# Pairing the reciprocal and gate product of two expert units in a two-layer mixture-of-experts tower

## What was changed

For an even unit VectorE waits for the deviations of this unit and of the next, and makes the reciprocals of both and their products with the gates in one operation each, 8 columns wide instead of 4. The odd unit makes neither and waits for no deviation of its own. The coefficients get four places instead of two, and two semaphores make way for VectorE's own step semaphore. The four large operations of each unit, and all other engines, are as they were.

```diff
-        coef = sb("coef", [P, 2, HT])
+        coef = sb("coef", [P, 4, HT])
...
-        inv_rdy = sem("inv_rdy")
-        cf_rdy = sem("cf_rdy")
...
             def weigh(u):
                 e, hf, k = u % E0, u // E0, u % 2
-                v.wait_ge(sd_rdy, u + 1)
-                v.reciprocal(inv[:, k], sd[:, u % 4]).then_inc(inv_rdy, 1)
-                v.wait_ge(inv_rdy, u + 1)
-                v.tensor_tensor(coef[:, k], inv[:, k], comb0[:, e, hf * HT:(hf + 1) * HT], ALU.mult).then_inc(cf_rdy, 1)
-                v.wait_ge(cf_rdy, u + 1)
+                if k == 0:
+                    v.wait_ge(sd_rdy, u + 2)
+                    step(v.reciprocal(inv[:], sd[:, u % 4:u % 4 + 2]))
+                    step(v.tensor_tensor(coef[:, u % 4:u % 4 + 2], inv[:], comb0[:, e:e + 2, hf * HT:(hf + 1) * HT],
+                                         ALU.mult))
                 if u >= 2:
                     v.wait_ge(added, u - 1)
                 for i in range(HT):
-                    ins = v.scalar_tensor_tensor(uu[:, k, i], y0(u)[:, i * D:(i + 1) * D], coef[:, k, i:i + 1],
+                    ins = v.scalar_tensor_tensor(uu[:, k, i], y0(u)[:, i * D:(i + 1) * D], coef[:, u % 4, i:i + 1],
                                                  m0_gamma[:, e], ALU.mult, ALU.mult)
```

## The computation

```python
def _moe_forward(x, Wg, W1, b1, W2, b2, gamma, beta):
    xf = x.reshape(-1, D)
    logits = xf @ Wg
    topv, topi = jax.lax.top_k(logits, TOP_K)
    gate_w = jax.nn.softmax(topv, axis=-1)
    h = jax.nn.relu(jnp.einsum('td,edh->teh', xf, W1) + b1[None])
    y = jnp.einsum('teh,ehd->ted', h, W2) + b2[None]
    mu = jnp.mean(y, axis=-1, keepdims=True)
    var = jnp.mean((y - mu) ** 2, axis=-1, keepdims=True)
    y = (y - mu) / jnp.sqrt(var + EPS) * gamma[None] + beta[None]
    y_sel = jnp.take_along_axis(y, topi[:, :, None], axis=1)
    return jnp.sum(gate_w[:, :, None] * y_sel, axis=1)
```

## The kernel as it stood

| what | before |
|---|---|
| median of 3 runs | 209.0 us (208.53 to 211.02) |
| profiled execution, its own time | 208.24 us |
| span of the profiled execution | 206.5 us |
| TensorE busy | 182.5 us (88%) |
| VectorE busy | 138.8 us (67%) |
| ScalarE busy | 103.7 us (50%) |
| GpSimd busy | 99.6 us (48%) |
| units' reciprocals (L1412) | 16, from 50.1 to 86.4 us |
| busy from 48 to 92 us (44 us) | TensorE 41.63, VectorE 39.01, ScalarE 38.10, GpSimd 25.83 us |

### One profiled run, no edit

One profiled execution on the slowest core, in us unless ns is written; L12 is line 12 of the kernel. 1 busy time (PEld: TensorE's weight loads), 2 busy tenths in 40 slices (PEclk: granted clock), 3 DMA queues, 4 the chain that ended last, 5 costly groups with the idle time before them and its releaser, 6 DMA issues. The chain is left out here.

```text
span 206.5 us, 4098 instructions
## 1 busy us (share of the span) xinstructions
PE 182.5 (88%) x1345; PEld 160.4 (78%) x1345; DVE 138.8 (67%) x500; ACT 103.7 (50%) x316; POOL 99.6 (48%) x128
## 2 busy tenths in 40 slices
PE   0687979799999789897899999869999999899991
PEld 0687877699788578675669798758889999889891
DVE  0176396497999998978799756854845444356575
ACT  2001478869889967993945561523223544232220
POOL 6247369758477476429999510278500000037300
PEclk9999999999999999999999999988999999999999
DMA  6959999200000000000000000079340111111103
GB/s 120 415 241 381 371 402 380 82 3 0 0 3 2 2 0 3 0 0 5 0 0 3 0 3 0 2 196 380 131 124 0 41 38 51 53 28 51 43 0 102
DMA packets 11909, 18.86 MB, mean 91 GB/s; under 512 B 1112, under 2 KB 8176, under 8 KB 11632
## 3 DMA queue, kind: packets, MB, share of 16 engines
q1 hardware_dynamic: 11040, 17.37, 23.8%
q0 software_dynamic: 512, 1.05, 1.7%
q10 hardware_dynamic: 336, 0.17, 0.8%
HBM read 15.58 MB, written 3.01 MB: 90 GB/s over the span
## 5 line engine op out<-in xcount | busy, mean ns | idle before, releaser
L800 ACT ACTIVATE gru<-bank 128x512 f32<-128x512 f32 x20 | 11.9, 597 | 32.1 <-PE bank L840 32.1
L613 POOL DMA_INDIRECT x_all<-ys,slot x8 | 7.7, 968 | 38.4 <-DMA ys<-w2c 36.2
L567 POOL TENSOR_TENSOR h<-h,x_all 128x512 f32<-128x512 f32 x15 | 19.2, 1279 | 11.3 <-DVE x_all L1419 8.3
L490 POOL TENSOR_TENSOR rstd<-ve,expo 128x4 f32<-128x4 f32 x8 | 8.6, 1069 | 27.4 <-DVE ve L1248 27.3
L1519 DVE TENSOR_TENSOR gru<-gru,bank 128x512 f32<-128x512 f32 x20 | 13.6, 686 | 10.4 <-PE bank L840 7.4
L861 PE MATMUL bank<-x_all 128*128 128x128 f32 x96 | 13.7, 306 | 7.4 <-DMA x_all<-in_x 6.9
L1194 PEld LDWEIGHTS bank<-m_w,gru 128*128 128x128 f32 x160 | 19.1, 192 | 0.6
L724 ACT ACTIVATE sqy<-bank 128x128 f32<-128x128 f32 x64 | 16.8, 279 | 5.3 <-PE bank L959 5.3
L1194 PE MATMUL bank<-m_w,gru 128*128 128x128 f32 x160 | 19.4, 275 | 0.0
L861 PEld LDWEIGHTS bank<-x_all 128*128 128x128 f32 x96 | 13.1, 219 | 7.9 <-POOL iota L486 6.9
L1419 DVE SCALAR_TENSOR_TENSOR x_all<-bank,coef,m_gamma 128x128 f32<-128x128 f32 x64 | 18.0, 345 | 0.6
(11 more groups left out here) (265 smaller groups left out, 510.0 us busy)
## 6 DMA issues: line engine op xcount, KB each, us to landing
m_w<-in_m_w SPq DMA_DIRECT2D x1, 3456.0 KB, 18.2
x_all<-in_x SPq DMA_DIRECT2D x1, 1536.0 KB, 6.9
x_all<-in_m_w SPq DMA_DIRECT2D x4, 384.0 KB, 4.5
x_all<-in_x SPq DMA_DIRECT2D x1, 1152.0 KB, 8.4
att_w<-in_m_w SPq DMA_DIRECT2D x3, 384.0 KB, 4.7
m_w<-in_m_w SPq DMA_DIRECT2D x2, 512.0 KB, 4.9
xs<-nothing SPq DMA_DIRECT2D x1, 960.0 KB, 20.4
ys<-w2c SPq DMA_DIRECT2D x15, 64.0 KB, 1.5
```

The source lines that it names most:

```text
L490: g.tensor_tensor(half(rstd, hf), half(ve, hf), expo[:], ALU.pow).then_inc(ln_rstd, 1)
L567: g.tensor_tensor(half(h, hf), half(h, hf), uu[:, u % 2], ALU.add).then_inc(added, 1)
L800: act.activation(sa[:, q % 3], bank[q % 3][:], ACT.Silu).then_inc(silu_rdy, 1)
```

## On the chip

The kernel now needs 2.7% more time.

The changed kernel took 215.25 us (median of 4, 213.77 to 215.62) against 208.86 us (median of 4, 208.53 to 211.02): 1.027 times the time before, with a 95% interval of 1.0185 to 1.0355. In a second series it took 213.75 us against 210.48 us, ratio 1.0151, interval 1.0094 to 1.0207. It is slower in both; how much depends on how long TensorE's clock was halved in the executions that happened to be measured. The mean granted clock of each execution shows this. The table sorts the times by it, over both series of the changed kernel and the 30 executions of the kernel before that have their clock on record; six of these, at 0.989 and 0.990 and 208.84 to 209.62 us, lie between its first two rows.

What follows compares the result with a forecast made beforehand. VectorE was taken as the layer's tight engine, though not binding everywhere; waits for ScalarE's roots outweigh at most 3.3 us saved. Attention starts 2.7 us late: 209.0 + 2.7 = 211.7 us, range 209.9 to 213.4.

Steps and rivals of the forecast that it cites:

- Main cause: VectorE, even units: each waits for the odd unit's deviation behind it; unit 6 was to wait 2.0 us.
- The operations' cost: VectorE: doubled operations, 8 columns wide, cost nearly the same as single ones; eight pairs save at most 3.3 us.
- the gain of some 1 us that the forecast held possible: Gates and last pair: waits fall into idle time, saved operations of some 1 us reach the end, 208.0 us.
- The delay up to attention: TensorE: attention starts about 2.7 us late, behind the low part that starts near 86.0 instead of 83.29.
- 1.6 us forecast: TensorE waits for unit 8's end at 72.82 without slack, so everything behind slips 1.6 us.
- the delay on the path through h: Last pair: a wait near 1.9 us; its path through h ends about 3.3 us late.
- the slack: TensorE's queue: some 0.6 us of the 3.3 us delay through h is slack.
- that nothing behind the layer would change: Behind the layer: nothing later gives the 2.7 us back, and no further cost is added to the sum.

## Looking back

### Why the forecast of 211.7 us was too low

- **Main cause, as predicted in kind.** The joint wait makes an even unit wait for a root that ScalarE makes later. In the profiled executions this put TensorE's first attention half 2.86 us later and its second half another 0.88 us, 3.74 us of the 6.4 us between the medians. VectorE's waits for roots grew from 1.0 to 7.6 us in this layer, while eight reciprocals and eight products fell away. With the joint wait alone and all operations single, the kernel took 215.36 us against 209.61 us; joined only in the three pairs whose roots were ready within 0.2 us, it took 210.44 us, no clear difference. So the wait costs, and neither the doubled operation nor VectorE's step semaphore, which both of these kernels use. Of what is left of the 6.4 us, 1.12 us is half clock ahead of the second expert layer; the remaining 1.5 us are not traced and fit the lower mean clocks of the executions that were compared.
- **The operations' cost was right.** The reciprocal took 178 ns on 4 columns and 211 ns on 8, the product 161 and 166 ns. The Trainium skill, page "VectorE: DVE Perf Modes", section "The TRN2 errata — SBUF-src ops pay a fixed extra latency per instruction", gives an fp32 `tensor_tensor` addition of N elements (N + 151) cycles at 0.96 GHz, a fixed cost beside one for each element. By that, an estimate, the product would take 161 ns on 4 columns and 166 ns on 8, and the trace agrees. The reciprocal's 33 ns for four more columns is a larger cost for each element, yet small beside the 178 ns. Joined operations returned 0.91 us of a wait that cost 3.77 us up to the first attention projection, both from the stretch between the layer's first product with the second weights and that projection (39.51 before, 43.28 with the wait alone, 42.37 us with both). Joined in the three pairs with ready roots alone they returned nothing there (39.50 us), so the gain of some 1 us that the forecast held possible did not come either.
- **The delay up to attention was right: 2.7 us forecast, 2.86 us measured.** The chain was the one described: unit 6 waits 1.58 us for the root of unit 7, the second half's gates follow, and TensorE, which already waited for unit 8, starts unit 11 1.79 us later (1.6 us forecast; all such times are less the 0.95 us that arose ahead of the layer). There ScalarE's relu of unit 11 now ends together with VectorE's unit 8, since TensorE had already been held up ahead of units 9 and 10 (0.74 and 1.05 us). Units 12 and 13 wait 2.26 us for their roots, the low part of the attention input comes late, and the first attention projection with it.
- **The step that failed first: the delay on the path through h.** The forecast had this path 3.3 us late, with 0.6 us of it ending in slack, so that the last pair's wait added nothing to the time. The addition to h came 4.48 us later and TensorE's second attention half 3.74 us (2.86 and 0.88): the slack was near its forecast, at 0.74 us, and the delay 1.2 us larger. The missing term is on ScalarE: between the roots of units 14 and 15 it copies the attention input, and that copy waits for VectorE's low part, itself late. ScalarE stood idle 0.85 us for it, and the root of unit 15, which began at 89.47 instead of 85.77 us, was 2.75 us late, while the roots of units 13 and 14 were 1.79 us late. With the last pair single again the stretch from the first to the second half's projections was 11.52 us instead of 12.54 us; with only the last pair joined it was 12.63 us against 11.66 us before.
- **The step that failed second: that nothing behind the layer would change.** The last pair opened a new gap of 0.98 us ahead of one of 1.48 us, and behind the two TensorE's granted clock fell to 0.50, the 1.2 GHz level, for about 3 us: products of 0.39 us took 0.63 us, and the stretch from the second half's projections to the second expert layer's ranks grew by 1.12 us (35.23 against 34.11 us). With extra products in the gaps it was 34.13 us and the clock stayed at 1.00. With the last pair single it was 34.10 us. The Trainium skill, page "TensorE: Matmul & The Clock Gate", section "What's actually happening", says that a gate passes all pulses or half of them by how busy the array was lately, and that its count runs free of the kernel's start. The trace agrees with the first: whole windows of it stand at 1.00 or at 0.50, and the fall came behind the gaps. The second no run here shows by itself, but it would fit that the fall stands in both profiles of the changed kernel and that two of its eleven executions had a mean clock of 1.000, which leaves room for none.
- **What is chance.** Of the 7.4 us between the two profiled spans, 0.95 us arose before the layer and 1.59 us behind the ranks. The second is a stretch of half clock in the second expert layer that lasted about 3 us in one profile and 7 us in the other; the kernel with three joined pairs, whose first attention half was not late, had the long one too. Compared at a mean clock of 0.991 to 1.000 the change costs 3.8 us (212.7 against 208.9 us), about the 3.74 us of the two delays, and with the gaps filled and the clock at 1.000 the changed kernel took as long, 212.58 to 212.82 us. The median of the first series, 6.4 us above, has half clock in it beyond that, and how much of this belongs to the change is open: the mean clock averaged 0.980 in eleven executions of the changed kernel, 0.984 in thirty of the kernel before and 0.992 in seven of the filled one. That the first series had mostly 0.975 was bad luck; the second took 213.75 us.

### What to carry to other kernels

Joining the small operations of two pipeline units makes the first wait for the second's input: before it is done, subtract in the trace the time at which the first starts from the time at which the second's input is there, for each pair. Here four of eight pairs were short of it by 0.7 to 2.2 us, more than the 0.4 us that a pair gives back. And where a delay lands on the engine that waits next, look at what its gaps do: TensorE pays for idle time twice if its clock falls behind it, as it did here for 1.1 us.

### What the runs showed of the hardware that was not expected

- A TensorE that was idle for 0.98 and 1.48 us, with 0.66 us of transposes between, ran the next 3 us at half clock in each of four profiles (two of the changed kernel, one with the last pair alone, one with the joint wait alone, where the first gap was 1.10 us); with the 1.48 us alone it did not in three (the kernel before, three joined pairs, all but the last pair). It need not: two executions of the changed kernel without a profile had a mean clock of 1.000.
- Executions of one unchanged kernel, the one before, lay between 208.64 us (mean clock 0.992) and 211.50 us (0.975): what the clock happens to do is worth 2 us, as much as a small change of the kernel, so medians of four are compared safely only with the mean clock beside them.
- Sixteen idle-filling products cost nothing that could be measured: at a mean clock of 1.000 the filled kernel took 212.58 to 212.82 us, the same without them 212.42 and 213.14 us.
